# Cross-attention scores in four quarters of the TensorE array: one head and 64 tokens a product, in place of two heads through zero-padded keys

### What is the reference?

```python
xs, xc = layernorm(state, ln_gamma, ln_beta), layernorm(context, ln_gamma, ln_beta)
q, k, v = split_heads(xs @ Wq + bq), split_heads(xc @ Wk + bk), split_heads(xc @ Wv + bv)
scores = einsum('bhqd,bhkd->bhqk', q, k) / sqrt(64)
attn = softmax(scores, axis=-1)
o = einsum('bhqk,bhkd->bhqd', attn, v)
out = merge_heads(o) @ Wo + bo + state
```

### What was edited?

The key tile loses its zero blocks and is [128, pairs, 77]. Each of the four token tiles of a pair now has four products in place of one: head a (64 rows of the array) times tokens c (64 columns of the array) with 77 moving columns. The results of head a go to bank a, tokens by partition, the four token tiles side by side; maxima, exponentials, reciprocals and division go by head instead of by half of the tokens, with the same numbers of instructions and elements. Both banks are filled to the end of the block, and its start waits once for all exponentials of the pair before. The copy of the keys is one instruction instead of two.

```diff
-        k_s = sb(st, "k_s", [P, PAIRS, W2])
+        k_s = sb(st, "k_s", [P, PAIRS, KEYS])
...
-            pool.memset(k_s[:, :, :], 0.0).then_inc(keys_zeroed, 1)
...
-                for a in range(2):
-                    rows, cols = slice(a * DH, (a + 1) * DH), slice(a * KEYS, (a + 1) * KEYS)
-                    dve.wait_ge(k_loaded, 16 * (b + 1))
-                    if used is not None:
-                        dve.wait_ge(scores_ready, used)
-                    nc.vector.tensor_copy(k_s[rows, pairs, cols], k_in[rows, pairs]).then_inc(keys_ready, 1)
+                dve.wait_ge(k_loaded, 16 * (b + 1))
+                if used is not None:
+                    dve.wait_ge(scores_ready, used)
+                nc.vector.tensor_copy(k_s[:, pairs, :], k_in[:, pairs]).then_inc(keys_ready, 1)
...
-                    for n in range(4):
-                        t, a = 2 * h + n // 2, n % 2
-                        last = nc.scalar.activation(prob[:, p % 2, t, a, 0:KEYS], ps_s[h][:, n * KEYS:(n + 1) * KEYS], ACT.Exp,
-                                                    bias=neg_max[:, p % 2, t, a:a + 1],
-                                                    accum_out=sums[:, p % 2, t, a:a + 1])
+                    for t in range(QT):
+                        last = nc.scalar.activation(prob[:, p % 2, t, h, 0:KEYS], ps_s[h][:, t * KEYS:(t + 1) * KEYS], ACT.Exp,
+                                                    bias=neg_max[:, p % 2, h, t:t + 1],
+                                                    accum_out=sums[:, p % 2, h, t:t + 1])
...
+                if not (first and p == 0):
+                    pe.wait_ge(exp_ready, 2 * j)
+                pe.nop(nofuse=True)
                 for t in range(QT):
-                    h = t // 2
-                    if t % 2 == 0 and not (first and p == 0):
-                        pe.wait_ge(exp_ready, 2 * j + h - 1)
-                    mm = nc.tensor.matmul(ps_s[h][:, (t % 2) * W2:(t % 2 + 1) * W2], query_tile(p, t),
-                                          k_s[:, p, :], start=True, stop=True)
-                    if t % 2 == 1:
-                        mm.then_inc(scores_ready, 1)
+                    for a in range(2):
+                        head = slice(a * DH, (a + 1) * DH)
+                        for c in range(2):
+                            toks = slice(c * DH, (c + 1) * DH)
+                            mm = nc.tensor.matmul(ps_s[a][toks, t * KEYS:(t + 1) * KEYS], query_tile(p, t)[head, toks],
+                                                  k_s[head, p, :], start=True, stop=True)
+                        if t == QT - 1:
+                            mm.then_inc(scores_ready, 1)
```

More of the change, by code:

```diff
@@ L591, in attend @@
         bo_b = sb(st, "bo_b", [P, D])
-        neg_max = sb(st, "neg_max", [P, 2, QT, 2])
-        sums = sb(st, "sums", [P, 2, QT, 2])
-        recip = sb(st, "recip", [P, 2, QT, 2])
+        neg_max = sb(st, "neg_max", [P, 2, 2, QT])
+        sums = sb(st, "sums", [P, 2, 2, QT])
+        recip = sb(st, "recip", [P, 2, 2, QT])
         ps_proj = [banks[0], banks[1]]
@@ L601, in attend @@
         v_loaded = sem("v_loaded")
-        keys_zeroed = sem("keys_zeroed")
         values_zeroed = sem("values_zeroed")
@@ L663, in batch @@
                 if not last:
-                    sp.wait_ge(keys_ready, 4 * b + 4)
+                    sp.wait_ge(keys_ready, 2 * b + 2)
                     load_keys(sp, g, next_key)
@@ L692, in divide @@
                 for h in range(2):
-                    pr = prob[:, p % 2, 2 * h:2 * h + 2].rearrange("p t a k -> p (t a) k")[:, :, 0:KEYS]
-                    rc = recip[:, p % 2, 2 * h:2 * h + 2].rearrange("p t a -> p (t a)")
+                    pr = prob[:, p % 2, :, h, 0:KEYS]
+                    rc = recip[:, p % 2, h]
                     pool.wait_ge(recip_ready, 2 * (PAIRS * b + p) + h + 1)
-                    pool.tensor_tensor(pr, pr, rc[:, :, None].to_broadcast([P, 4, KEYS]), ALU.mult).then_inc(probs_ready, 1)
-            pool.memset(k_s[:, :, :], 0.0).then_inc(keys_zeroed, 1)
+                    pool.tensor_tensor(pr, pr, rc[:, :, None].to_broadcast([P, QT, KEYS]), ALU.mult).then_inc(probs_ready, 1)
             pool.memset(v_r[:, KB - 1], 0.0).then_inc(values_zeroed, 1)
@@ L743, in maxima @@
                     dve.wait_ge(scores_ready, 2 * (PAIRS * b + p) + h + 1)
-                    nc.vector.tensor_reduce(neg_max[:, p % 2, 2 * h:2 * h + 2, :].rearrange("p t a -> p (t a)"),
-                                            ps_s[h][:, 0:2 * W2].rearrange("p (t k) -> p t k", k=KEYS),
+                    nc.vector.tensor_reduce(neg_max[:, p % 2, h], ps_s[h][:, 0:QT * KEYS].rearrange("p (t k) -> p t k", k=KEYS),
                                             AX_X, ALU.max, negate=True).then_inc(max_ready, 1)
@@ L758, in reciprocals @@
                     dve.wait_ge(exp_ready, 2 * (PAIRS * b + p) + h + 1)
-                    nc.vector.reciprocal(recip[:, p % 2, 2 * h:2 * h + 2, :], sums[:, p % 2, 2 * h:2 * h + 2, :]).then_inc(recip_ready, 1)
+                    nc.vector.reciprocal(recip[:, p % 2, h], sums[:, p % 2, h]).then_inc(recip_ready, 1)
             def output_low(b, half):
@@ L776, in add_residual @@
                 nc.vector.tensor_tensor(o_out[:, t % 2, :], ps_o[t][:, :], x_bo[:, t, :], ALU.add).then_inc(out_ready, 1)
-            dve.wait_ge(keys_zeroed, 1)
             copy_keys(0, 0, None)
@@ L922, in scores @@
                 if p == 0:
-                    pe.wait_ge(keys_ready, 4 * b + 2)
+                    pe.wait_ge(keys_ready, 2 * b + 1)
                 if p == KEYS_EARLY:
-                    pe.wait_ge(keys_ready, 4 * b + 4)
+                    pe.wait_ge(keys_ready, 2 * b + 2)
+                if not (first and p == 0):
+                    pe.wait_ge(exp_ready, 2 * j)
+                pe.nop(nofuse=True)
                 for t in range(QT):
-                    h = t // 2
-                    if t % 2 == 0 and not (first and p == 0):
-                        pe.wait_ge(exp_ready, 2 * j + h - 1)
-                    mm = nc.tensor.matmul(ps_s[h][:, (t % 2) * W2:(t % 2 + 1) * W2], query_tile(p, t),
-                                          k_s[:, p, :], start=True, stop=True)
-                    if t % 2 == 1:
-                        mm.then_inc(scores_ready, 1)
+                    for a in range(2):
[6 more added lines that the diff above has]
+                            mm.then_inc(scores_ready, 1)
             def weigh_values(b, half, first):
```

### What did one profiled run look like?

The page is one execution under the profiler, slowest core; times in us unless marked ns, Lnnn a source line. Parts: engine busy times, 40 slices in busy tenths (PEclk is TensorE's granted clock), DMA queues, the critical chain, the costliest instruction groups (busy, mean ns, idle before and its releaser), DMA issues.

```text
span 2309.9 us, 58975 instructions
## 1 busy us (share of the span) xinstructions
PE 2222.4 (96%) x22032; PEld 1855.2 (80%) x22032; DVE 1297.1 (56%) x2696; ACT 1029.4 (45%) x4735; POOL 699.4 (30%) x793
## 2 busy tenths in 40 slices
PE   6999889999999999999999999999999999999998
PEld 5888678888888888888888888888888888888886
DVE  7333465655566655665555566656566555566542
ACT  3222254454444544444444454454454444454442
POOL 2000233333333323333333333333333333333231
PEclk9999999999999999999999999999999999999999
DMA  6342322322222222323222222232322222222221
GB/s 238 111 137 100 99 70 79 81 63 80 75 61 75 66 77 82 82 77 82 74 68 82 62 74 65 71 82 82 82 77 82 69 73 77 61 79 59 77 59 51
DMA packets 114308, 187.07 MB, mean 81 GB/s; under 512 B 42208, under 2 KB 42208, under 8 KB 114272
## 3 DMA queue, kind: packets, MB, share of 16 engines
q1 hardware_dynamic: 105632, 165.59, 26.0%
q10 hardware_dynamic: 8640, 20.98, 2.3%
HBM read 132.00 MB, written 54.53 MB: 81 GB/s over the span
## 4 chain that ended last, share of the span: by engine, by line
PE 67%; DVE 10%; ACT 6%; issue 5%; POOL 0%; DVEq 0%; POOLq 0%
PE bank L38 19%; PE bank L39 18%; PE bank L40 18%; PE bank L930 8%; ACT prob L855 6%; DVE x_n L153 3%; DVE x_stats L128 3%; PE bank L898 3%; DVE o_s L766 2%; DVE neg_max L744 1%; PE bank L950 1%; DVE x_mv L137 0%; DVE recip L759 0%; DVEq L743 0%; POOL x_s L167 0%
## 5 line engine op out<-in xcount | busy, mean ns | idle before, releaser
L696 POOL TENSOR_TENSOR prob<-prob,recip 128x308 f32<-128x308 f32 x512 | 390.3, 775 | 1264.4 <-DVE recip L759 1257.7
L855 ACT ACTIVATE prob<-bank,neg_max 128x77 f32<-128x77 f32 x2048 | 633.9, 337 | 294.4 <-DVE neg_max L744 294.4
L744 DVE TENSOR_REDUCE neg_max<-bank 128x4 f32<-128x308 f32 x512 | 235.2, 474 | 514.4 <-PE bank L930 507.1
L842 ACT ACTIVATE q_s<-bank,bq_c 128x512 f32<-128x512 f32 x256 | 175.9, 687 | 752.8 <-PE bank L40 723.4
L855 ACT ACTIVATION_READ_ACCUMULATOR prob<-bank,neg_max 128x1 f32 x2048 | 442.2, 216 | 0.0
L38 PE MATMUL bank<-wo_s,o_s 128*128 128x512 f32 x1024 | 423.2, 413 | 1.4 <-DVE o_s L766 1.4
L38 PE MATMUL bank<-x_s,wq_s 128*128 128x512 f32 x1024 | 415.5, 406 | 7.6 <-POOL x_s L167 7.2
L39 PE MATMUL bank<-x_s,wq_s 128*128 128x512 f32 x1024 | 407.4, 398 | 0.0
L40 PE MATMUL bank<-x_s,wq_s 128*128 128x512 f32 x1024 | 407.4, 398 | 0.0
L39 PE MATMUL bank<-wo_s,o_s 128*128 128x512 f32 x1024 | 405.9, 396 | 0.0
L40 PE MATMUL bank<-wo_s,o_s 128*128 128x512 f32 x1024 | 405.0, 395 | 0.0
(11 more groups left out here) (79 smaller groups left out, 2129.6 us busy)
## 6 DMA issues: line engine op xcount, KB each, us to landing
x_in<-in_x SPq DMA_DIRECT2D x32, 1024.0 KB, 5.5
v_r<-v_scratch SPq DMA_DIRECT2D x128, 256.0 KB
x_bo<-in_x SPq DMA_DIRECT2D x32, 1024.0 KB, 5.8
out<-o_out SPq DMA_DIRECT2D x128, 256.0 KB, 2.1
v_scratch<-v_st ACTq DMA_DIRECT2D x20, 512.0 KB, 3.6
k_scratch<-k_st ACTq DMA_DIRECT2D x40, 256.0 KB, 2.0
k_in<-k_scratch SPq DMA_DIRECT2D x32, 308.0 KB, 3.2
v_r<-v_scratch SPq DMA_DIRECT2D x128, 52.0 KB
```

What stands on the lines that cost most here:

```text
L696: pool.tensor_tensor(pr, pr, rc[:, :, None].to_broadcast([P, 4, KEYS]), ALU.mult).then_inc(probs_ready, 1)
L744: nc.vector.tensor_reduce(neg_max[:, p % 2, 2 * h:2 * h + 2, :].rearrange("p t a -> p (t a)"), ps_s[h][:, 0:2 * W2].rearrange("p (t k) -> ...
L842: nc.scalar.activation(q_s[:, p % 2, :].rearrange("d (t q i) -> d q t i", t=QT, q=QUADS), ps_proj[Q_BANK[p]][:, :].rearrange("d (q t i) -> ...
L855: last = nc.scalar.activation(prob[:, p % 2, t, a, 0:KEYS], ps_s[h][:, n * KEYS:(n + 1) * KEYS], ACT.Exp, bias=neg_max[:, p % 2, t, a:a + ...
```

### How fast was the old version?

| | before |
|---|---|
| measured time, median of three | 2309.46 us |
| profiled execution: its time / its span | 2311.93 us / 2309.9 us |
| TensorE products (PE), busy | 2222.4 us (96%) |
| TensorE weight loads (PEld), busy | 1855.2 us (80%) |
| VectorE (DVE), busy | 1297.1 us (56%) |
| ScalarE (ACT), busy | 1029.4 us (45%) |
| GpSimd (POOL), busy | 699.4 us (30%) |
| mean granted TensorE clock | 0.996 |

### What was predicted before the run?

The prediction took TensorE, busy 96% of the span, to bound the kernel. Six score blocks in each of 32 batches, 0.3 us shorter each, gave 58 us, less a few for new waits: 2257 us, range 2225 to 2295 us.

### Faster or slower?

The kernel needs nearly the same time, 0.21% more.

The kernel with the change takes 2314.59 us (median of 13 runs, 2306.57 to 2317.10), the kernel before 2308.29 us (13 runs): ratio 1.0021, 95% interval 1.0012 to 1.0031. It is slower by about 6 us; 2257 us had been forecast.

A forecast was written before the change was run, and what follows sets the result against it.

The forecast's parts named there:

- TensorE bounds the kernel, and what a block is shorter by, the end should see: Whole kernel: TensorE busy 96% of the span, so the end sees a shorter score block, except at later waits.
- The sum: Score blocks: six of eight per batch gain, in 32 batches 192 times 0.3 us, 58 us, less a few.
- the 0.8 to 0.85 us that were forecast: Score block: 0.5 us for 32 records, about 0.1 us going out, as much for going in and the no-op.
- Two blocks of eight gain nothing, and a few us more for new waits: After scores of pairs 1 and 2 TensorE already waits, 1.2 and 0.35 us; a few us off for waits elsewhere.
- The rival that was named: Score blocks: quarters don't overlap, 32 records make 2.1 us, 256 blocks add 1 us each, about 2560 us; slower 0.08.

### Why was the prediction wrong?

**The main cause: the longer instruction stream of TensorE's loop, which the prediction did not count.** It put no cost on more instructions. Four score products in place of one raise the loop from 1312 to 1696 weight loads and products a batch. The changed kernel shows 284 instruction fetches instead of 26 and a stall of about 2 us a batch. With nothing changed but where the loop begins in the program (some 128 instructions later, by 32 tiny products with unused results at TensorE's start) there are 32 fetches, no such stall, and 2281.92 us instead of 2314.59: ratios of 0.9882 and 1.0021 to the kernel before, 1.39% or 32 us. This turned a gain of 26 us into a loss of 6. The Trainium skill ("Runtime: NRT & Kernel Launch", "Instruction fetch mechanics") describes a 2048-instruction store for TensorE, filled in 16 KiB blocks of 256, and a fetch when a taken branch leads out of the current two blocks. The size of a block agrees (4.65 MB in 284 fetches are 16.4 KB each), the rule for branches only in part: a loop of 1696 instructions and some 40 more, shorter than that store, was fetched anew on each of its 28 returns, 9 blocks a time, but the same loop in another place, just as much longer than two blocks, on none. Why the place decides stays open; that it does is what the run shows.

**How the stall costs what it does.** Part of it only stands where TensorE would have waited for the low part of o (of the weighted values, which free their banks with it) anyway: the changed kernel has 4.4 us of that wait in all, the one with the loop moved 61.1 us. What is left is about 0.7 us in batches at full clock (62.3 to 63.0 us, on the mean 62.7, against 62.0), and in 15 of 28 batches some 1.6 us more, because the clock granted after the stall is 0.51 for about 3.5 us.

**"TensorE bounds the kernel, and what a block is shorter by, the end should see": half right.** A block, the scores of one pair of heads (eight a batch), was to become 0.3 us shorter. Take the waits for o and for the normalised x of the next batch out of a batch at full clock, and TensorE's own work fell from 61.74 us (63.18 - 1.14 - 0.30) to 59.33 us (62.0 - 2.01 - 0.66): 2.4 us, in eight blocks 0.3 us each, just what was forecast for one. The sum was right by luck. A block is 0.69 us long and takes 0.10 us more for going in, near the 0.8 to 0.85 us that were forecast, but 1.14 us was its old length only ahead of the weighted values, whose tiles are small; elsewhere it was 0.94 to 1.05 us. So the six blocks ahead of full-size products gained 0.15 to 0.25 us each, the two ahead of the weighted values 0.35, some 2.0 us together. The rest, 0.45 us, came from the output projection, which the change did not touch (last section).

**"Two blocks of eight gain nothing, and a few us more for new waits": too small.** The wait for o grew from 1.14 to 2.01 us a batch and that for x from 0.30 to 0.66, 1.23 us together, where 0.6 us (two blocks) had been taken off. The chain to the low part of o runs from the maxima of the batch's first scores (pair 0) through ScalarE's exponentials and VectorE's statistics of the next x, and as both heads are ready only at the block's end, these maxima start 0.80 us after the start of that block instead of 0.73. So the shorter block of pair 0 brings the chain nothing, and three blocks of eight end in longer waits, not two. With these statistics moved out of the chain, the change (its loop moved) takes the kernel from 2266.16 to 2225.88 us, 40 us, where the waits had left 26.

**The low clock comes with the longer gaps.** After the old waits of 1.14 us no weighted values ran slow. After the 2.01 us waits, 10 of 28 batches with the loop moved run them at the lower level and take 0.75 us more, 0.3 us a batch on the mean; of this the sum had nothing.

**The rival that was named was not the one.** That quarters would not overlap is refuted: the 32 records of a block take 0.69 us, not the 2.1 us that were feared. Halves of the array (64 rows, all 128 columns) in their place save nothing: 1.05 us a block, 2357.93 us for the kernel.

### What carries over to other kernels?

Before splitting a product into smaller ones inside a loop, count the weight loads and products of the loop as instructions and look at the number of instruction fetches in the profile: a loop that is not fetched anew can begin to be by a few hundred more, and then even its place in the program matters. When an engine near 100% gets faster, follow each wait it already has back to where its chain begins: what gets shorter between that point and the wait gains nothing, and the gap can cost clock besides.

### What did the runs show of the hardware that was not expected?

- A loop of some 1740 TensorE instructions was fetched anew on every pass (9 blocks of 16.4 KB) or not at all, by its starting place alone: 284 or 32 fetches, 32 us.
- The granted clock stayed full after the gaps of 1.14 us in each batch of the kernel before. After gaps of 1.66 to 2.3 us it was at half in some batches and full in others of the same kernel (4.62 and 2.98 us for the same 192 records after the same 2.01 us).
- The output projection's products follow each other at 0.229 to 0.230 us on the mean in all six kernels with the narrower key tile, and at 0.234 us in both with the wide one; the query projections stay at 0.233 to 0.234 us. The tiles behind the key tile lie at other addresses since, but that this is the reason was not tried.
- Tiny fp32 products in one and the same part of the array took 0.14 us each on the mean, 0.07 us for each of their two records and in part at the low clock, while 192 records over all eight parts pass in 2.91 us, 0.015 us each.
